# The first 128 tokens' expert outputs gathered during the expert tiles, and the last stage's rounds reordered

## The edit

Four gathers of expert outputs, those of the first 128 tokens, are issued among the row gathers, after the row gathers of expert tiles 44, 48, 52 and 56. They read only the first 32 tiles' outputs. VectorE adds them at tiles 62 to 65. After the expert stage TensorE does mixing, hidden, V and alpha products of the first 128 tokens, then 8 warming products, then the mixing of the second 128 tokens. In the rounds, hidden and V products come first, then the transposes of the tile before, alpha, the next mixing and the U product; ScalarE's order follows.

```diff
@@ -27,9 +27,11 @@
 SH = 4
 NM = MOE_TILES + NT
 OVER_AT = (SH + 9, SH + 26)
-
-
-WARM_START, WARM_FIRST_NORM, WARM_FIRST_COPY, WARM_COMBINE = 40, 16, 3, 24
+EARLY_AT = (44, 48, 52, 56)
+COMBINE_AT = SH + EARLY_AT[-1] + 2
+
+
+WARM_START, WARM_FIRST_NORM, WARM_FIRST_COPY, WARM_COMBINE = 40, 16, 3, 8
 EPS = 1e-6
 NORM_MIN = 1e-12
 THETA = 10000.0
@@ -521,6 +523,13 @@
                                                    cst[:, C_TOK + i:C_TOK + i + 1], ALU.is_equal, ALU.mult)
                 last.then_inc(pool_lanes_ready, 1)
 
+            def pick_up(i, k):
+
+                rows = yd[0:E * P, :] if i == 0 else yd
+                pool.indirect_dma_start(out=yg[:, i % 2, k, :], out_offset=None, in_=rows,
+                                        in_offset=bass.IndirectOffsetOnAxis(ap=slot_i[:, i, k:k + 1], axis=0)
+                                        ).then_inc(picked_up[i % 2][k], 16)
+
             pool.wait_ge(sources_ready, 1)
             for c in range(NC):
                 pool.wait_ge(xn_stored[c], 16 * CT)
@@ -533,17 +542,21 @@
                 pool.indirect_dma_start(out=xg[:, n % XB, :], out_offset=None, in_=xd,
                                         in_offset=bass.IndirectOffsetOnAxis(ap=src_i[:, n // E, n % E:n % E + 1], axis=0)
                                         ).then_inc(gathered[n % XB], 16)
-
-            pool.wait_ge(slots_ready, 1)
-            for k in range(XB):
-                pool.wait_ge(y_stored[k], 16 * len(range(k, MOE_TILES, XB)))
-            for i in range(NT):
+                if n == EARLY_AT[0]:
+
+                    pool.wait_ge(slots_ready, 1)
+                    for b in range(XB):
+                        pool.wait_ge(y_stored[b], 16 * len(range(b, E, XB)))
+                if n in EARLY_AT:
+                    pick_up(0, EARLY_AT.index(n))
+
+            for b in range(XB):
+                pool.wait_ge(y_stored[b], 16 * len(range(b, MOE_TILES, XB)))
+            for i in range(1, NT):
                 if i >= 2:
                     pool.wait_ge(combined, i - 1)
                 for k in range(K):
-                    pool.indirect_dma_start(out=yg[:, i % 2, k, :], out_offset=None, in_=yd,
-                                            in_offset=bass.IndirectOffsetOnAxis(ap=slot_i[:, i, k:k + 1], axis=0)
-                                            ).then_inc(picked_up[i % 2][k], 16)
+                    pick_up(i, k)
 
         @block.scalar
         def _(act):
@@ -734,23 +747,13 @@
             copy_z(0)
             hidden_relu(0)
             for i in range(NT):
-                if i == 0:
-                    copy_z(1)
-                    alpha_of(0)
-                    hidden_relu(1)
-                    copy_vxT(0)
-                elif i < NT - 1:
-                    alpha_of(i)
+                if i:
+                    hidden_relu(i)
+                    copy_vxT(i - 1)
+                if i + 1 < NT:
                     copy_z(i + 1)
-                    if i < NT - 2:
-                        copy_vxT(i)
-                        hidden_relu(i + 1)
-                    else:
-                        hidden_relu(i + 1)
-                        copy_vxT(i)
-                else:
-                    alpha_of(i)
-                    copy_vxT(i)
+                alpha_of(i)
+            copy_vxT(NT - 1)
 
         @block.vector
         def _(dve):
@@ -1008,6 +1011,16 @@
                 for i in range(SH):
                     nc.vector.tensor_tensor(h_sb[:, i, :], h_sb[:, i, :], xs[:, i, :], ALU.add).then_inc(shared_added, 1)
                     yield
+
+            def combine(i, k):
+
+                dve.wait_ge(picked_up[i % 2][k], 16 * (i // 2 + 1))
+                ins = nc.vector.scalar_tensor_tensor(out=h_sb[:, i, :], in0=yg[:, i % 2, k, :], scalar=w4[:, i, k:k + 1],
+                                                     in1=h_sb[:, i, :], op0=ALU.mult, op1=ALU.add)
+                if k < K - 1:
+                    link(ins)
+                else:
+                    ins.then_inc(combined, 1)
 
             def shared_add(m):
 
@@ -1100,20 +1113,15 @@
                     over_sources()
                 if m > OVER_AT[1] + 1:
                     next(pieces, None)
+                if 0 <= m - COMBINE_AT < K:
+
+                    dve.wait_ge(weights_ready, NC)
+                    dve.wait_ge(shared_added, SH)
+                    combine(0, m - COMBINE_AT)
                 if shared_tile(m - 2) is not None and m - 2 >= SH:
                     shared_add(m - 2)
             for m in range(NM - 2, NM):
                 shared_add(m)
-
-            def combine(i):
-
-                for k in range(K):
-                    dve.wait_ge(picked_up[i % 2][k], 16 * (i // 2 + 1))
-                    ins = nc.vector.scalar_tensor_tensor(out=h_sb[:, i, :], in0=yg[:, i % 2, k, :], scalar=w4[:, i, k:k + 1],
-                                                         in1=h_sb[:, i, :], op0=ALU.mult, op1=ALU.add)
-                    if k < K - 1:
-                        link(ins)
-                ins.then_inc(combined, 1)
 
             def softmax_alpha(i):
                 a = al[:, i % 2]
@@ -1137,13 +1145,12 @@
                 dve.wait_ge(o_filled, i + 1)
                 nc.vector.tensor_tensor(h_sb[:, i, :], ps[:, 6 + i % 2, 0:H], h_sb[:, i, :], ALU.add).then_inc(final_ready, 1)
 
-            dve.wait_ge(weights_ready, NC)
             dve.wait_ge(shared_added, NT)
             dve.wait_ge(ld_l1, 16 * 6)
-            combine(0)
             for i in range(NT):
                 if i + 1 < NT:
-                    combine(i + 1)
+                    for k in range(K):
+                        combine(i + 1, k)
                 softmax_alpha(i)
                 scale_vx(i)
                 if i:
@@ -1510,8 +1517,7 @@
 
             pe.wait_ge(ld_l1, 16 * 6)
             pe.wait_ge(wbd_ready[1], 16 * BT)
-            pe.wait_ge(shared_added, NT)
-            keep_warm(WARM_COMBINE)
+            pe.wait_ge(h_made, NM)
 
             def transpose_vx(i):
                 pe.wait_ge(vx_ready, i + 1)
@@ -1569,25 +1575,27 @@
                 last.then_inc(vx_filled, 1)
 
             mix_tokens(0)
+            pe.wait_ge(shared_added, NT)
             hidden_product(0)
-            for i in range(NT - 1):
+            vx_product(0)
+            alpha_product(0)
+            keep_warm(WARM_COMBINE)
+            mix_tokens(1)
+            for i in range(1, NT - 1):
+                hidden_product(i)
                 vx_product(i)
+                transpose_vx(i - 1)
                 alpha_product(i)
-                if i:
-                    low_rank_out(i - 1, 0)
-                    low_rank_out(i - 1, 1)
                 mix_tokens(i + 1)
-                if i == 0 or i == NT - 2:
-                    hidden_product(i + 1)
-                    transpose_vx(i)
-                else:
-                    transpose_vx(i)
-                    hidden_product(i + 1)
+                low_rank_out(i - 1, 0)
+                low_rank_out(i - 1, 1)
+            hidden_product(NT - 1)
+            transpose_vx(NT - 2)
             alpha_product(NT - 1)
             vx_product(NT - 1)
             low_rank_out(NT - 2, 0)
+            low_rank_out(NT - 2, 1)
             transpose_vx(NT - 1)
-            low_rank_out(NT - 2, 1)
             low_rank_out(NT - 1, 0)
             low_rank_out(NT - 1, 1)
```

## What the kernel has to compute

```python
# layer 0, second half: xf are the normed tokens, cw the weights of the 4 chosen experts
hmid = silu(xf @ weg[e]) * (xf @ weu[e]) * cw[:, e]
moe_y = sum over e of hmid @ wed[e]
x = x + resid2 + moe_y + shared
# layer 1
z = einsum('bct,bcd->bdt', x, w[subjects])      # tokens of one sequence mixed
h = relu(z @ W1 + b1)
alpha = softmax(h @ W2 + b2)                    # 8 values per token
vx = einsum('krd,bsd->bskr', V, z)              # 8 * 64 values per token
x = x + sum over k of alpha_k * (U_k @ vx_k)
```

## Where the time went without the edit

| | |
|---|---|
| median of 3 runs | 386.31 us (385.43 to 386.67) |
| profiled execution, its own time | 382.2 us |
| its span in the trace | 380.4 us |
| TensorE busy | 360.0 us, 95% |
| VectorE busy | 229.2 us, 60% |
| GpSimd busy | 174.1 us, 46% |
| ScalarE busy | 141.4 us, 37% |
| granted TensorE clock | 1.00 |

### Its profile

One profiled execution on the slowest core, in us unless ns is written; L12 is line 12 of the kernel. 1 busy time (PEld: TensorE's weight loads), 2 busy tenths in 40 slices (PEclk: granted clock), 3 DMA queues, 4 the chain that ended last, 5 costly groups with the idle time before them and its releaser, 6 DMA issues.

```text
span 380.4 us, 7360 instructions
## 1 busy us (share of the span) xinstructions
PE 360.0 (95%) x2507; PEld 257.3 (68%) x2507; DVE 229.2 (60%) x680; ACT 141.4 (37%) x441; POOL 174.1 (46%) x161
## 2 busy tenths in 40 slices
PE   8979999999999999999985979999999998799996
PEld 3534445454545888888874968898888886478774
DVE  2357525977775875556774557837765444476652
ACT  0321110105025115151144757677777772133331
POOL 2004715877846003334336646447555503777500
PEclk9999999999999999999999999999999999999999
DMA  5792000000003999451003598876555651334400
GB/s 166 217 390 46 2 0 2 0 2 3 2 2 84 292 284 321 170 184 67 28 14 66 149 233 196 213 176 185 174 151 171 147 114 61 110 114 123 124 29 28
DMA packets 26707, 46.02 MB, mean 121 GB/s; under 512 B 6608, under 2 KB 21200, under 8 KB 25648
## 3 DMA queue, kind: packets, MB, share of 16 engines
q1 hardware_dynamic: 20288, 32.39, 25.9%
q0 software_dynamic: 4656, 12.72, 15.2%
q10 hardware_dynamic: 1728, 0.46, 0.6%
HBM read 34.93 MB, written 10.62 MB: 120 GB/s over the span
## 4 chain that ended last, share of the span: by engine, by line
PE 77%; DMA 12%; DVE 4%; POOL 2%; issue 2%; ACT 1%; SPq 0%; DVEq 0%; POOLq 0%; ACTq 0%
PE ps L1201 17%; PE ps L1294 15%; PE ps L1384 7%; PE ps L1425 6%; PE ps L1390 6%; DMA arena<-normed_tokens,src_i 5%; PE ps L1360 4%; PE ps L1231 4%; PE ps L1529 3%; PE ps L1567 3%; DMA arena<-wv 3%; PE ps L1276 2%; PE ps L1255 2%; POOL arena L544 2%; PE ps L1549 2%
## 5 line engine op out<-in xcount | busy, mean ns | idle before, releaser
L533 POOL DMA_INDIRECT arena<-normed_tokens,src_i x63 | 60.7, 964 | 46.3 <-PE ps L1360 34.8
L504 POOL TENSOR_TENSOR arena<-arena 128x1024 f32<-128x1024 f32 x20 | 47.1, 2357 | 57.0 <-DVEq L805 56.9
L1201 PE MATMUL ps<-xT,arena 128*128 128x512 f32 x160 | 70.9, 597 | 1.8 <-DMA arena<-wv 1.8
L1294 PE MATMUL ps<-arena 128*128 128x256 f32 x256 | 61.9, 387 | 0.0
L1201 PEld LDWEIGHTS ps<-xT,arena 128*128 128x128 f32 x160 | 29.7, 190 | 37.7 <-issue 34.3
L1294 PEld LDWEIGHTS ps<-arena 128*128 128x128 f32 x256 | 46.2, 190 | 5.7 <-issue 0.2
L897 DVE SCALAR_TENSOR_TENSOR arena<-arena,ps 128x128 f32<-128x128 f32 x71 | 20.4, 288 | 45.1 <-ACT arena L629 44.8
L621 ACT ACTIVATE arena<-ps,ln_sb 128x128 f32<-128x128 f32 x142 | 43.9, 365 | 9.4 <-PE ps L1360 8.9
L520 POOL TENSOR_SCALAR ring<-iota,rank_k,cst 128x128 f16<-128x128 f16 x28 | 21.8, 791 | 53.9 <-DVE rank_k L883 53.9
L544 POOL DMA_INDIRECT arena<-expert_out,slot_i x32 | 30.5, 953 | 24.8 <-DMA expert_out<-arena 15.4
L799 DVE TENSOR_TENSOR arena<-ps,cst 128x1024 f32<-128x1024 f32 x20 | 24.2, 1212 | 24.8 <-PE ps L1201 24.8
(11 more groups left out here) (173 smaller groups left out, 514.7 us busy)
## 6 DMA issues: line engine op xcount, KB each, us to landing
expert_out<-arena SPq DMA_DIRECT2D x63, 128.0 KB, 2.8
arena<-wed SPq DMA_DIRECT2D x2, 2048.0 KB, 10.9
arena<-x SPq DMA_DIRECT2D x2, 1024.0 KB, 7.5
arena<-wq SPq DMA_DIRECT2D x1, 2048.0 KB, 9.1
arena<-wo SPq DMA_DIRECT2D x1, 2048.0 KB, 15.3
arena<-weg SPq DMA_DIRECT2D x1, 2048.0 KB, 11.4
arena<-weu SPq DMA_DIRECT2D x1, 2048.0 KB, 17.5
arena<-weg SPq DMA_DIRECT2D x1, 1536.0 KB, 10.6
```

The lines of the kernel that those rows point to most:

```text
L504: nc.gpsimd.tensor_tensor(dst, a, b, ALU.add).then_inc(rope_done, 1)
L533: pool.indirect_dma_start(out=xg[:, n % XB, :], out_offset=None, in_=xd, in_offset=bass.IndirectOffsetOnAxis(ap=src_i[:, n // E, n % E:n % ...
L1201: last = nc.tensor.matmul(slot(job)[:, e, :], w, xT[:, hc, c * CW:(c + 1) * CW], start=(hc == 0), stop=(hc == HC - 1))
L1294: last = nc.tensor.matmul(ps[:, B_WO[t % 2], 0:H], oT[:, h, i * P:(i + 1) * P], wo_sb[:, h, :], start=(h == 0), stop=(h == HQ - 1))
```

## On the chip

Faster: a run takes 1.5% less time than it did.

The changed kernel takes 380.63 us (median of 4 runs, 377.18 to 380.91) against 385.87 us before in the same comparison (4 runs, 385.15 to 386.67): a ratio of 0.9854, 95% interval 0.9812 to 0.9895. The prediction was 381.0 us, range 379.4 to 383.4.

What follows compares the result with a forecast made beforehand. Bound first by GpSimd's gathers, then by TensorE, where the change acts. 386.3 us less 5.0 us (gathers) and 0.3 us (the rest) gave 381.0 us, range 379.4 to 383.4.

Steps and rivals of the forecast that it cites:

- four gathers of expert outputs left the chain: Last stage: four of eight gathers leave the chain, so the second 128 tokens' mixing product starts 4.96 us earlier.
- the first tokens' products fill the time of the warming products: After the expert tiles: products of the first 128 tokens fill the time of TensorE's 24 warming products, 5.34 us.
- The rest is the same matmuls in another order: Last stage after the second mixing product: the same matmuls, reordered; 0.3 us less in the sum.
- 0.9 us won back where rounds wait for ScalarE: Rounds of the last stage: up to 0.9 us won back where they now wait for ScalarE.
- 0.4 us lost to the third gathers: Last stage: a wait of about 0.4 us for the third tokens' gathers.
- One extra gather in four should therefore be caught up: Expert tiles: GpSimd waits 0.68 us per row gather for TensorE, so each moved gather's 1.25 us should be caught up.
- Its strongest way to slower: Expert tiles: each moved gather delays the next row by 1.25 us plus 3.2 us landing; up to 17.8 us, near 390 us.

## Afterwards

### Why the prediction was right

**The main cause: four gathers of expert outputs left the chain.** With the early gathers and additions alone, and the rounds of the last stage in the old order, the kernel took 380.63 us against 385.2 us (ratio 0.9891, interval 0.9853 to 0.9928). In the traces the second mixing product moves from 12.1 us to 7.1 us after the first late gather, and this repeats in three traces with the early gathers and three without. The prediction put this at 4.96 us, the distance of the first two mixing products in the trace of before, which is four gathers of 1.24 us (0.94 us on GpSimd and 0.30 us to the next): measured 4.95. With the whole change the kernel took 380.63 us against 385.87 us.

**That the first tokens' products fill the time of the warming products: right.** The first tokens' four products ran from 324.66 to 329.1 us, and the warming products after them ended half a microsecond before the second mixing. The granted clock was 1.00 from 320 to 376 us, so 16 warming products fewer cost no clock there. That TensorE's clock can fall is seen near 208 us, in a second trace of the unchanged kernel too: 0.50 for two microseconds after TensorE had been busy for 0.55 of two microseconds, waiting 1.45 us for the first gathered rows. In the first trace of that kernel it waited 1.42 us there and the clock stayed at 1.00. The Trainium skill, TensorE: Matmul & The Clock Gate, "What's actually happening", tells of two levels, 1.2 and 2.4 GHz; the trace agrees, with 0.50 and 1.00 in those stretches.

**"The rest is the same matmuls in another order", with at most 0.9 us won back where rounds wait for ScalarE and 0.4 us lost to the third gathers: wrong in its reason, and the term was mis-sized.** The sum counted 0.3 us, and the traces have 1.99 us, of which five full rounds of 5.67 us instead of 5.98 us make 1.55 us. Nothing was won back from ScalarE. TensorE's waits for it from the second mixing to the end, all outside the five full rounds (columns: line, released by, us in total, times, longest), are these in the kernel before:

```profile
PE ps L1549 <- ACT arena L710: 0.9, 2, 0.5
PE ps L1558 <- ACT arena L717: 0.3, 1, 0.3
```

and these in the changed kernel, 1.2 us in both:

```profile
PE ps L1555 <- ACT arena L723: 0.5, 1, 0.5
PE ps L1535 <- ACT arena L742: 0.5, 1, 0.5
PE ps L1564 <- ACT arena L730: 0.3, 1, 0.3
```

Of the 0.4 us for the third tokens' gathers, 0.2 us are seen, as a wait of the third mixing's weight loads. What the full rounds waited for is VectorE. The weight loads of the kernel before (TensorE's load timeline: start us, us, engine, line, operation, and the idle time before with its releaser) show it:

```profile
338.20 0.63 PEld L1539 LDWEIGHTS ps<-wbd,h_sb 128*128 128x128 f32 x4
339.03 0.42 PEld L1521 LDWEIGHTS ps<-cst,arena 128*128 128x128 f32 x4 [0.20 <-DVE arena L1132]
...
344.95 0.31 PEld L1521 LDWEIGHTS ps<-cst,arena 128*128 128x128 f32 x3 [0.16 <-DVE arena L1132]
```

and those of the changed kernel:

```profile
346.45 0.14 PEld L1527 LDWEIGHTS ps<-cst,arena 128*128 128x128 f32 x1 [0.24 <-issue]
346.88 0.36 PEld L1527 LDWEIGHTS ps<-cst,arena 128*128 128x128 f32 x3 [0.29 <-issue]
347.20 0.53 PEld L1564 LDWEIGHTS ps<-arena 128*128 128x128 f32 x4
```

Before, the transposes stood right after the mixing product, and VectorE's scaling of the V product (L1132) finished 0.16 to 0.35 us too late for their weight loads, in each of the five rounds. Now the tile's scaling has the next tile's hidden and V products to finish in, and the first load of the transposes (346.45) runs under the V product, which ends at 347.04. On the chain of waits the transposes (L1521, now L1527) fall from 0.63 to 0.44 us, the hidden product from 1.00 to 0.89, the U product from 1.83 to 1.73; the mixing grows from 0.44 to 0.55. The Trainium skill, TensorE: Matmul & The Clock Gate, "Architectural detail", says that TensorE's queue can take weight loads ahead of matmuls in flight; the trace agrees, with that load begun 0.59 us before the V product's end. That the order makes the rounds shorter is shown, as the new order alone has rounds of 5.67 us too; that the late weight loads are why is read from the traces, for the 0.19 us of the transposes, and why the hidden and the U product gain 0.1 us each was not tried.

In whole time this part isn't settled: the new order alone gave 384.58 us against 385.2 us, with an interval that includes no difference, though the trace had 1.9 us less in the last stage; and with the early gathers in both, the kernel took 380.63 us in the old order and 380.60 us in the new.

**"One extra gather in four should therefore be caught up": right for GpSimd, wrong for TensorE.** GpSimd was back to waiting for TensorE three gathers after each moved one. But the looked-up tiles took 51.6 to 51.9 us in three traces with early gathers and 50.6 to 51.1 us in three without, about 0.8 us more between the means (51.76 and 50.92 us); the last five starts of looked-up products hold 0.7 to 0.8 us of it. The prediction had no such cost in its sum, and what makes these products late stays open. Its strongest way to slower, rows late by a whole gather and a landing each time, didn't occur: in the first trace of the changed kernel TensorE's weight loads waited 0.3 us in all for rows from 260 us on.

**The sum.** Predicted were 5.0 us from the gathers and 0.3 us from the order. The stages of the traces give 4.95 + 1.99 - 0.8 = 6.1 us, and the timed medians 5.2 us; the 0.9 us between the two can't be placed. The two misses, a gain of 1.7 us that wasn't counted and a cost of 0.8 us that wasn't either, have opposite signs; the forecast time of 381.0 us owes part of its closeness to 380.63 us to that.

### What to carry to other kernels

Where a chain is a queue of equal steps at a fixed pace, count which steps the first consumer needs, and look whether some depend only on work that was done long before: here four gathers of 1.24 us each read outputs of the first 32 tiles alone. A tail bound by TensorE moves whole when its start moves, as the early gathers alone showed. When rounds are reordered, price each matmul group by its place as well as its size: here the transposes, whose operand came just too late from VectorE, took 0.19 us less with the hidden and V products ahead of them.

### What the runs showed of the hardware

- The order of the same six matmul groups changed a round from 5.98 to 5.67 us at a granted clock of 1.00, in three traces of either order.
- A gather of 128 x 256 f32 took 2.7 us from its start to its landing in the last stage, and rows gathered in the last looked-up tiles 5.8 us in the median. The Trainium skill, DMA: Bandwidth & Descriptors, "Anatomy of one DMA — SWDGE (gpsimd) path", has about 2.0 us fixed plus the bytes over 436 GB/s; for 131 KB that is an estimate of 2.3 us by that page, and the trace has 0.4 us more in the last stage, and 3.5 us more in the looked-up tiles, beside stores and other gathers.
- The stage between the first gathered rows and the looked-up tiles took 56.4 to 61.0 us in six traces of kernels that don't differ there, and the granted clock fell to 0.50 near its start in some and not in others. One pair of traces says little on a change of 5 us; the stages that the change touches repeated within 0.13 us.
